# Four-column-group mix and statistics matmuls, and a head that shares image 0 between three engines

## The chip, the cores and the metric

The program runs on the 8 cores of one Trainium2 chip. The batch of 128 images is split by image: each core computes 16 of them and the cores exchange nothing. The metric is the device time of the slowest core in microseconds (us), lower is better.

## What is computed

An image is 128 channels of 48 by 48 pixels in float32. The layer normalises each image in 32 groups of 4 channels, convolves each channel with its own taps (32 centre channels with a 3x3 kernel, and 24 channels each along rows, columns and the two diagonals with 5 taps), mixes the channels with a matrix, and adds the result to its input.

```python
def _gn(v, G=32, eps=1e-5):
    ...
    m = jnp.mean(g, axis=(2, 3, 4), keepdims=True)
    s = jnp.var(g, axis=(2, 3, 4), keepdims=True)
    return ((g - m) / jnp.sqrt(s + eps)).reshape(v.shape)
...
out_cen = mix(cen2cen, yc) + mix(par2cen, yh + yv) + mix(dia2cen, yd1 + yd2)
od_cen = mix(cen2dir, yc)
out_dirs = [od_cen + mix(dir2dir, t) for t in (yh, yv, yd1, yd2)]
return jnp.concatenate([out_cen] + out_dirs, axis=1)
...
x = x + _L0_conv_ref(_gn(x), ...)
```

## The kernel before

An image is cut into NCH = 5 chunks of rows (10, 10, 10, 10, 8 rows: 480 pixels, the last 384), and T = 80 chunks are numbered through. Chunk 5m is the first of image m. float32 accuracy comes from pairs of float16 numbers: a high part and what is left over, the low part. Each chunk passes these stages:

- **Load.** SP loads an image in two halves into `images` (8 slots), `load` (L272), in steps set by `LOAD_AHEAD`.
- **Statistics.** DVE takes `bn_stats` of each chunk (`stats_piece`, L461), `channel_stats` joins them. TensorE averages over the groups with two tiny float32 matmuls into `stat_ps` (`means` L713, `variances` L718), which use the full array of 128 columns. ACT takes the root (`deviation`, L405), DVE makes scale and bias in six small steps, the last of which raises `norm_ready`. `chain_step` and `chain_steps` say in which step each piece of this chain stands.
- **Normalise.** ACT writes the normalised chunk in float32 (`normalised_chunk`, `xn`, L379) and its high part in float16 (`high_part`, L385). POOL subtracts to get the low part (`low_part`, L343). The table `normalised(t)` says how many chunks ACT has normalised before step t.
- **Stack.** Nine DMAs an image copy `split` into `stacked` (`stack_copy`, L255): channel k to four array rows, of which three hold the high, the high and the low part. Copies 0 and 1 need all five high parts, copy 2 the low parts. Three large ones go through SP's queue (a wait each on the parts), six small ones through POOL's (`stack_rest`), behind POOL's five low parts.
- **Convolve.** TensorE's `conv(t)` (L693) waits until all nine copies of the image have landed (`wait_stacked`), then runs 9 rounds of 4 matmuls; each of the 4 has 32 columns of weights and writes its own 32 partitions of `y_ps`, a column group of the array.
- **Split y.** ACT scales the result to float16 (`y_hi`, L400), DVE takes the rest (`y_lo`, L539).
- **Mix.** `mix(t)` (L704) is 3 matmuls with 128 columns of weights into `out_ps`.
- **Add and store.** DVE adds to the image (`add_residual`, L546), SP stores halves (L276).

Each engine runs its own list strictly in order; the lists are written by hand in steps t = 0 to 79. In step t TensorE runs `conv(t)`, then `mix(t - 3)`, and in two steps an image `means` or `variances`. ACT runs `y_hi(t)`, which waits for `conv(t)`, and only then normalises the chunks that `normalised` gives to step t:

```python
for t in range(T):
    ...
    y_hi(t)
    ...
    for i in range(normalised(t), normalised(t + 1)):
        normalise(i)
```

So the last chunk of image m is normalised in step 5m - 7 (m from 4 on), and conv(5m) follows seven steps behind. Ahead of the steps stands the head: images 0 to 3 have their statistics written out by hand on DVE. In it POOL normalises three chunks of image 0 and takes their low parts, DVE does the other two, and POOL issues the six small copies; ACT makes high parts alone.

## Time and profile before

| | us |
|---|---|
| median of 3 runs | 261.37 (260.6 to 261.45) |
| the profiled execution | 261.26 |
| its span on the profiled core (6, the slowest) | 259.5 |
| spans of the eight cores | 253.8 to 259.5 |
| TensorE matmul busy | 223.3 (86%) |
| VectorE (DVE) busy | 177.5 (68%) |
| ScalarE (ACT) busy | 160.9 (62%) |
| GpSimd (POOL) busy | 144.3 (56%) |
| DMA moved by the core | 67.90 MB, mean 262 GB/s |

The time is 1.8 us longer than the span: the span runs from the first to the last instruction of the core. Busy shares are averages over the whole span, so the head has to be read apart from the steady part. In rows of the profile PE is TensorE's matmul, PEld its weight load, SPq and POOLq are issues of DMAs. `x36` counts instructions, `128*32` is rows by columns of the weights, and a bracket gives the idle time before and what ended it.

### The profile page before, as it was taken

To read this page: it belongs to the slowest core of one execution; us is meant where nothing else is said; L and a number is where in the kernel's file an instruction comes from. 1 tells how busy PE (TensorE), PEld (TensorE's weight loads), DVE (VectorE), ACT (ScalarE), POOL (GpSimd) and SP (SyncE) were. 2 spreads that over 40 slices of the span, in tenths; PEclk is the share of its full clock that TensorE was granted. 3 is DMA by queue.
4 is the path that set the end of the run, shared out by engine and by line. 5 is a ranking of instruction groups with operands and counts; after the bars stand their busy time and mean duration, and the time that the engine had idled before them with its cause. 6 is when DMAs were issued, how large, how long until landed. Compare 5 with 4: busy or idle time off the path is not lost.

```text
span 259.5 us, 7832 instructions; the slowest of 8 cores (253.8 to 259.5 us)
## 1 busy us (share of the span) xinstructions
PE 223.3 (86%) x3196; PEld 112.1 (43%) x3196; DVE 177.5 (68%) x414; ACT 160.9 (62%) x252; POOL 144.3 (56%) x185
## 2 busy tenths in 40 slices
PE   0261096489999999999999999999999999999994
PEld 0221053135555454545454555545454544444441
DVE  2799449927867786868686868777778464545454
ACT  8052435726779777778686877777777777722220
POOL 9378529543576866575756575757484848350000
PEclk9996589959999999999999999999999999999999
DMA  6995904997198999797989897979593938485134
GB/s 156 289 323 169 380 3 136 354 324 258 72 308 312 312 390 335 308 326 303 316 339 311 327 318 315 319 319 327 207 332 136 333 138 314 155 313 227 60 124 182
DMA packets 21490, 67.90 MB, mean 262 GB/s; under 512 B 6480, under 2 KB 7376, under 8 KB 21456
## 3 DMA queue, kind: packets, MB, share of 16 engines
q1 hardware_dynamic: 13776, 52.66, 56.3%
q0 software_dynamic: 7680, 14.75, 17.6%
q8 instruction: 25, 0.41, 0.6%
q14 instruction: 9, 0.07, 0.1%
HBM read 19.05 MB, written 18.87 MB: 146 GB/s over the span
## 4 chain that ended last, share of the span: by engine, by line
PE 80%; DMA 6%; DVE 6%; issue 3%; POOL 2%; ACT 2%; SPq 0%; DVEq 0%; POOLq 0%; ACTq 0%
PE y_ps L693 58%; PE out_ps L704 20%; DMA stacked<-split 3%; DMA images<-x 3%; DVE piece_stats L461 1%; ACT split L385 1%; POOL stacked L255 1%; DVE spread L475 1%; PE stat_ps L713 1%; DVE y_sb L539 1%; PE stat_ps L718 1%; DVE images L546 1%; POOL split L343 1%; DVE norm_scale L498 0%; SPq L280 0%
## 5 line engine op out<-in xcount | busy, mean ns | idle before, releaser
L693 PE MATMUL y_ps<-stacked,conv_w 128*32 128x480 f16 (+1 forms) x2880 | 161.6, 367 | 13.3 <-DMA stacked<-split 8.5
L343 POOL TENSOR_TENSOR split<-xn_piece,split 128x480 f16<-128x480 f32 (+1 forms) x75 | 77.6, 1042 | 76.6 <-ACT split L385 68.3
L693 PEld LDWEIGHTS y_ps<-stacked,conv_w 128*32 128x32 f16 x2880 | 80.2, 97 | 78.0 <-issue 36.1
L539 DVE SCALAR_TENSOR_TENSOR y_sb<-y_ps,y_scale,y_sb 128x480 f16<-128x480 f32 (+1 forms) x80 | 55.5, 695 | 62.1 <-ACT y_sb L400 62.1
L400 ACT ACTIVATE y_sb<-y_ps,y_scale 128x480 f16<-128x480 f32 (+1 forms) x80 | 51.4, 643 | 67.3 <-PE y_ps L693 67.2
L385 ACT ACTIVATE split<-images,norm_bias,norm_scale 128x480 f16<-128x480 f32 (+1 forms) x80 | 60.1, 760 | 2.6 <-DVE norm_bias L503 2.6
L704 PE MATMUL out_ps<-y_sb,mix_w 128*128 128x480 f16 (+1 forms) x240 | 60.9, 364 | 0.0
L379 ACT ACTIVATE xn_piece<-images,norm_bias,norm_scale 128x480 f32<-128x480 f32 (+1 forms) x73 | 55.4, 760 | 0.0
L255 POOL DMA_DIRECT2D stacked<-split x96 | 52.2, 546 | 2.5 <-PE y_ps L693 0.4
L461 DVE BATCH_NORM_STATS2 piece_stats<-images 128x6 f32<-128x480 f32 (+1 forms) x80 | 49.4, 628 | 4.6 <-DMA images<-x 4.6
L546 DVE SCALAR_TENSOR_TENSOR images<-out_ps,images 128x480 f32<-128x480 f32 (+1 forms) x80 | 50.0, 628 | 0.0
L704 PEld LDWEIGHTS out_ps<-y_sb,mix_w 128*128 128x128 f16 x240 | 17.3, 98 | 38.9 <-issue 19.3
L713 PE MATMUL stat_ps<-chan_stats,tables 128*128 128x1 f32 x32 | 5.4, 238 | 15.0 <-DVE chan_stats L465 15.0
L405 ACT ACTIVATE std<-stat_ps,eps 128x1 f32<-128x1 f32 x16 | 4.0, 249 | 22.1 <-PE stat_ps L718 22.1
L713 PEld LDWEIGHTS stat_ps<-chan_stats,tables 128*128 128x128 f32 x32 | 6.4, 214 | 18.3 <-issue 11.2
L718 PEld LDWEIGHTS stat_ps<-spread,tables 128*128 128x128 f32 x32 | 6.2, 205 | 6.1 <-DVE spread L475 4.7
L718 PE MATMUL stat_ps<-spread,tables 128*128 128x1 f32 x32 | 5.3, 234 | 3.9 <-DVE spread L475 3.9
L324 POOL MEMSET stacked<- 128x5212 uint32 (+1 forms) x2 | 7.7, 3898 | 0.3 <-POOLq L812 0.3
L470 DVE TENSOR_TENSOR mean_gap<-chan_stats,stat_ps 128x1 f32<-128x1 f32 x16 | 2.4, 147 | 6.6 <-PE stat_ps L713 6.5
L475 DVE SCALAR_TENSOR_TENSOR spread<-mean_gap,chan_stats 128x1 f32<-128x1 f32 x16 | 6.2, 388 | 0.1
L329 POOL TENSOR_SCALAR images<-images,norm_scale,norm_bias 128x480 f32<-128x480 f32 (+1 forms) x3 | 2.6, 890 | 5.8 <-DVE norm_bias L503 5.8
L725 PE MATMUL out_ps<-stacked 128*96 128x480 f16 x12 | 5.0, 608 | 0.0
(41 smaller groups left out, 47.8 us busy)
## 6 DMA issues: line engine op xcount, KB each, us to landing
stacked<-split SPq DMA_DIRECT2D x48, 299.8 KB, 3.7
stacked<-split POOLq DMA_DIRECT2D x96, 149.9 KB, 5.1
images<-x SPq DMA_DIRECT2D x15, 720.0 KB, 9.3
out<-images SPq DMA_DIRECT2D x15, 720.0 KB, 7.3
images<-x SPq DMA_DIRECT2D x15, 432.0 KB, 7.8
out<-images SPq DMA_DIRECT2D x15, 432.0 KB, 4.4
images<-x SPq DMA_DIRECT2D x2, 480.0 KB, 5.8
out<-images SPq DMA_DIRECT2D x4, 240.0 KB, 2.1
```

What stands on the lines that cost most here:

```text
L255: eng.dma_start(stacked[SLOTS * a + copy:SLOTS * (b - 1) + copy + 1:SLOTS, e, :, BASE:BASE + SPAN], split[SLOTS * a:SLOTS * b, n, copy // ...
L343: nc.gpsimd.tensor_tensor(rows(split[:, m % NR, 1, :], at, ROWS[c]), xn(t).rearrange("p (r w) -> p r w", w=HW), rows(split[:, m % NR, 0, : ...
L379: return nc.scalar.activation(xn(t), pixels(images[:, m % XR, :], c), ACT.Identity, bias=norm_bias[:, m % 4:m % 4 + 1], scale=norm_scale[: ...
L385: nc.scalar.activation(rows(split[:, m % NR, 0, :], ROW0[c] * PITCH, ROWS[c]), px.rearrange("p (r w) -> p r w", w=HW), ACT.Identity, bias= ...
L400: nc.scalar.activation(y_sb[:, t % YS, 0, 0:n], y_ps[:, t % YR, 0:n], ACT.Identity, scale=y_scale[:, 0:1]).then_inc(y_hi_made, 1)
L461: nc.vector.bn_stats(piece_stats[:, m % 2, c, :], pixels(images[:, s, :], c)).then_inc(stats_made, 1)
L539: nc.vector.scalar_tensor_tensor(y_sb[:, t % YS, 1, 0:n], y_ps[:, t % YR, 0:n], y_scale[:, 0:1], y_sb[:, t % YS, 0, 0:n], ALU.mult, ALU.su ...
L546: nc.vector.scalar_tensor_tensor(px, out_ps[:, t % OR, 0:ROWS[c] * HW], 1.0 / Y_SCALE, px, ALU.mult, ALU.add).then_inc(added, 1)
L693: mm = nc.tensor.matmul(y_ps[WIDE * j:WIDE * (j + 1), t % YR, 0:ROWS[c] * HW], conv_w16[:, j, k, :], rows(stacked[:, m % ER, j, :], BASE + ...
L704: mm = nc.tensor.matmul(out_ps[:, t % OR, 0:n], mix_w16[:, w, :], y_sb[:, t % YS, y, 0:n], start=(k == 0), stop=(k == 2))
L713: nc.tensor.matmul(stat_ps[:, 2 * (m % 2):2 * (m % 2) + 1], group_mean, chan_stats[:, m % 2, 0:1], start=True, stop=True).then_inc(group_m ...
L718: nc.tensor.matmul(stat_ps[:, 2 * (m % 2) + 1:2 * (m % 2) + 2], group_mean, spread[:, :], start=True, stop=True).then_inc(group_var_made, 1)
```

## The change

Four things change together.

1. `mix`, `means` and `variances` issue four matmuls of 32 columns each, one for each column group, where one of 128 columns stood. The work is the same; the mode of the array is that of the convolution.
2. The head: image 0 is loaded in pieces of 1, 2 and 2 chunks and the tables through ACT's queue; POOL normalises chunks 2 and 3, ACT chunk 4, DVE 0 and 1; DVE takes the low parts of 0 to 2, POOL of 3 and 4; the six small copies of image 0 are issued by ACT; DVE's statistics of image 1 stand behind the weight tables; two of the operations on the mix weights move to ACT and two conversions to float32 go.
3. Only images 0 and 1 have hand-written statistics; the chains of images 2 and later stand in the steps (`FIRST` 4 to 2).
4. The tables of the order: `normalised`, `measured`, `chain_step`, `LOAD_AHEAD` 27 to 22. The last chunk of image m is now normalised in step 5m - 6 (m from 7), 5m - 5 (m = 4 to 6), 11 (m = 3) and 8 (m = 2; before, step 4).

```diff
@@ -74,18 +74,25 @@
 MIX_LAG, STORE_LAG = 3, 5
-NORM_FIRST, NORM_AHEAD = 10, 11
-STATS_AHEAD = 21
-LOAD_AHEAD = 27
-CHAIN_AHEAD = 17
-LATE_MEANS = (4,)
-FIRST = 4
-ON_VECTOR = 2
+NORMALISED = [10, 10, 10, 10, 10, 10, 12, 13, 14, 16, 17, 18, 20, 21, 22, 23, 25]
+NORM_AHEAD = 9
+MEASURED = [11, 13, 15, 17, 19, 20, 21, 22, 24, 25, 26, 28, 29]
+STATS_AHEAD = 18
+LOAD_AHEAD = 22
+CHAIN_STEP = {2: 1, 3: 4, 4: 8, 5: 12}
+CHAIN_AHEAD = 14
+FIRST = 2
+LOADED = 5
+ON_VECTOR = 3
...
 WARM_UP = 12
+PIECES = [(0, 0), (1, 2), (3, 4)]
@@ -213,24 +220,25 @@
-            for done, n in ((stack_loaded[m % ER], COPIES), (rest_loaded[m % ER], 2 * COPIES)):
-                eng.wait_ge(done, 16 * n * (m // ER + 1))
+            eng.wait_ge(stack_loaded[m % ER], 16 * COPIES * (m // ER + 1))
+            eng.wait_ge(first_rest_loaded if m == 0 else rest_loaded[m % ER],
+                        16 * 2 * COPIES * (m // ER + (1 if m % ER or m == 0 else 0)))
...
-            return min(T, t + NORM_AHEAD, NORM_FIRST + (t if t > 1 else 0) + max(0, t - 2 * NCH - 2) // 2)
+            return NORMALISED[t] if t < len(NORMALISED) else min(T, t + NORM_AHEAD + (1 if t >= 6 * NCH else 0))
...
-            return NCH * (FIRST + 1) if t <= NCH else min(T, t + STATS_AHEAD)
+            return MEASURED[t] if t < len(MEASURED) else min(T, t + STATS_AHEAD)
...
-            return NCH * m - CHAIN_AHEAD
+            return CHAIN_STEP[m] if m in CHAIN_STEP else NCH * m - CHAIN_AHEAD
...
-            return (3, 4, 5) if m in LATE_MEANS else (2, 4, 5)
+            return (2, 3, 4) if m < 4 else (1, 2, 3) if m == 4 else (1, 3, 4)
@@ -275,16 +283,16 @@
-            for k, (first, last) in enumerate(((0, 1), (2, 3), (4, 4))):
+            for k, (first, last) in enumerate(PIECES):
...
                 sp.dma_start(images[:, 0, a:b], x_d[0, :, a:b]).then_inc(first_loaded[k], 16)
-                if k == 1:
-                    sp.dma_start(tables[:, :], tables_in).then_inc(tables_loaded, 16)
-            for m in (1, 2, 3):
+            for m in (1, 2):
...
                     load(m, h)
+            load(3, 0)
...
                 stack_copy(sp, 0, copy, 0, stack_loaded[0])
+            load(3, 1)
@@ -301,7 +309,7 @@
                             store(m, h)
-                for m in range(FIRST + 1, B):
+                for m in range(LOADED, B):
@@ -352,11 +364,10 @@
                 pool.wait_ge(stack_zeroed[e], ZEROED[e])
-            for t in range(ON_VECTOR, NCH):
+            for t in (2, 3):
...
                 low_part(t)
-            stack_rest(0)
@@ -406,6 +417,7 @@
+            act.dma_start(tables[:, :], tables_in).then_inc(tables_loaded, 16)
@@ -419,25 +431,34 @@
+            normalised_chunk(NCH - 1).then_inc(second_xn_made, 1)
+            for copy in range(2):
+                for part in (1, 2):
+                    stack_copy(act, 0, copy, part, first_rest_loaded)
+            act.wait_ge(y_scale_made, 1)
+            nc.scalar.activation(mix_rows, mix_rows, ACT.Identity, scale=mix_inv[:, 0:1]).then_inc(mix_scaled, 1)
+            act.wait_ge(mix_scaled, 1)
+            nc.scalar.activation(mix_w16[:, 0, :], mix_rows, ACT.Identity).then_inc(mix_scaled, 1)
+            for part in (1, 2):
+                stack_copy(act, 0, 2, part, first_rest_loaded)
...
+            y_hi(0)
...
-            for t in range(NCH, NORM_FIRST):
+            for t in range(NCH, NCH + 3):
...
-            for t in range(ON_POOL, NORM_FIRST):
-                if t == NORM_FIRST - 2:
-                    deviation(FIRST - 2)
+            y_hi(1)
+            for t in range(NCH + 3, 2 * NCH):
+                high_part(t)
+            normalised_chunk(ON_POOL).then_inc(second_xn_made, 1)
+            y_hi(2)
+            for t in range(ON_POOL + 1, 2 * NCH):
...
-            act.wait_ge(y_scale_made, 1)
-            for t in range(T):
+            for t in range(EARLY_Y, T):
...
-                if t == 2:
-                    deviation(FIRST - 1)
@@ -569,10 +594,9 @@
                 link(nc.vector.tensor_tensor(tap_hi16[:], tap_scaled[:], tap_scaled[:], ALU.max))
-                link(nc.vector.tensor_tensor(tap_hi32[:], tap_hi16[:], tap_hi16[:], ALU.max))
-                link(nc.vector.tensor_tensor(tap_lo32[:], tap_scaled[:], tap_hi32[:], ALU.subtract))
+                link(nc.vector.tensor_tensor(tap_lo32[:], tap_scaled[:], tap_hi16[:], ALU.subtract))
                 hi, lo = tables[:, T_PART:T_PART + 1], tables[:, T_PART + 1:T_PART + 2]
-                link(nc.vector.tensor_tensor(tap_part[:], tap_hi32[:], spread_over(hi), ALU.mult))
+                link(nc.vector.tensor_tensor(tap_part[:], tap_hi16[:], spread_over(hi), ALU.mult))
@@ -590,11 +614,8 @@
             def part_mix():
-                w = mix_rows
-                link(nc.vector.tensor_scalar(w, w, mix_inv[:, 0:1], None, ALU.mult))
-                link(nc.vector.tensor_copy(mix_w16[:, 0, :], w))
-                link(nc.vector.tensor_copy(mix_hi32[:], mix_w16[:, 0, :]))
-                nc.vector.tensor_tensor(mix_w16[:, 1, :], w, mix_hi32[:], ALU.subtract).then_inc(mix_made, 1)
+                dve.wait_ge(mix_scaled, 2)
+                nc.vector.tensor_tensor(mix_w16[:, 1, :], mix_rows, mix_w16[:, 0, :], ALU.subtract).then_inc(mix_made, 1)
@@ -612,54 +633,22 @@
             scale_and_bias(0)
-            stats_piece(1, 0)
             dve.wait_ge(norm_ready, 1)
-            first_normalise(0)
-            first_low_part(0)
-            stats_piece(1, 1)
-            first_normalise(1)
-            stats_piece(1, 2)
-            first_low_part(1)
-            stats_piece(1, 3)
-            stats_piece(1, 4)
-            channel_stats(1)
+            for t in range(2):
+                first_normalise(t)
+                first_low_part(t)
+            first_low_part(2)
...
                 weight_table(j)
+            mix_scales()
+            for c in range(NCH):
+                stats_piece(1, c)
+            channel_stats(1)
+            part_mix()
...
             channel_spread(1)
-            for c in range(2):
-                stats_piece(2, c)
+            stats_piece(2, 0)
             scale_and_bias(1)
-            for c in range(2, NCH):
-                stats_piece(2, c)
-            channel_stats(2)
-            mix_scales()
-            part_mix()
-            channel_gap(2)
-            channel_spread(2)
-            for c in range(2):
-                stats_piece(3, c)
-            scale_and_bias(2)
-            for c in range(2, NCH):
-                stats_piece(3, c)
-            channel_stats(3)
-            stats_piece(FIRST, 0)
-            for t in range(EARLY_Y - 1):
-                y_lo(t)
-            channel_gap(3)
-            channel_spread(3)
-            stats_piece(FIRST, 1)
-            inverse(3)
-            stats_piece(FIRST, 2)
-            inverse_scaled(3)
-            newton_product(3)
-            y_lo(EARLY_Y - 1)
-            newton_cube(3)
-            stats_piece(FIRST, 3)
-            scale(3)
-            stats_piece(FIRST, 4)
-            bias(3)
@@ -701,8 +689,10 @@
                 for k, (w, y) in enumerate(((0, 0), (1, 0), (0, 1))):
-                    mm = nc.tensor.matmul(out_ps[:, t % OR, 0:n], mix_w16[:, w, :], y_sb[:, t % YS, y, 0:n],
-                                          start=(k == 0), stop=(k == 2))
+                    for j in range(TILES):
+                        own = slice(WIDE * j, WIDE * (j + 1))
+                        mm = nc.tensor.matmul(out_ps[own, t % OR, 0:n], mix_w16[:, w, own], y_sb[:, t % YS, y, 0:n],
+                                              start=(k == 0), stop=(k == 2))
@@ -710,13 +700,19 @@
                 wait(pe, norm_ready, m)
-                nc.tensor.matmul(stat_ps[:, 2 * (m % 2):2 * (m % 2) + 1], group_mean, chan_stats[:, m % 2, 0:1],
-                                 start=True, stop=True).then_inc(group_mean_made, 1)
+                for j in range(TILES):
+                    own = slice(WIDE * j, WIDE * (j + 1))
+                    mm = nc.tensor.matmul(stat_ps[own, 2 * (m % 2):2 * (m % 2) + 1], group_mean[:, own],
+                                          chan_stats[:, m % 2, 0:1], start=True, stop=True)
+                mm.then_inc(group_mean_made, 1)
...
                 pe.wait_ge(spread_made, m + 1)
-                nc.tensor.matmul(stat_ps[:, 2 * (m % 2) + 1:2 * (m % 2) + 2], group_mean, spread[:, :],
-                                 start=True, stop=True).then_inc(group_var_made, 1)
+                for j in range(TILES):
+                    own = slice(WIDE * j, WIDE * (j + 1))
+                    mm = nc.tensor.matmul(stat_ps[own, 2 * (m % 2) + 1:2 * (m % 2) + 2], group_mean[:, own],
+                                          spread[:, :], start=True, stop=True)
+                mm.then_inc(group_var_made, 1)
@@ -735,17 +731,10 @@
-                if t == 0:
-                    means(FIRST - 2)
-                    variances(FIRST - 2)
-                if t == 3:
-                    variances(FIRST - 1)
...
                     mix(i)
-                if t == 2:
-                    means(FIRST - 1)
```

ACT in the head before: `deviation` of image 1, its high parts, its float32 chunks, then the steps (y_sb rows are `y_hi`; xn_piece and split rows behind them are image 2's first chunks).

```order
L405 ACTIVATE std<-stat_ps,eps 128x1
L385 ACTIVATE split<-images,norm_bias,norm_scale 128x10x48 x4
L385 ACTIVATE split<-images,norm_bias,norm_scale 128x8x48
L379 ACTIVATE xn_piece<-images,norm_bias,norm_scale 128x480
L405 ACTIVATE std<-stat_ps,eps 128x1
L379 ACTIVATE xn_piece<-images,norm_bias,norm_scale 128x480
L379 ACTIVATE xn_piece<-images,norm_bias,norm_scale 128x384
L400 ACTIVATE y_sb<-y_ps,y_scale 128x480 x2
L379 ACTIVATE xn_piece<-images,norm_bias,norm_scale 128x480
L385 ACTIVATE split<-images,norm_bias,norm_scale 128x10x48
```

The same place of ACT's list in the change, from the copies of image 0 on.

```order
L263 DMA stacked<-split 8x4x2398 x2
L416 ACTIVATE std<-stat_ps,eps 128x1
L411 ACTIVATE y_sb<-y_ps,y_scale 128x480
L396 ACTIVATE split<-images,norm_bias,norm_scale 128x10x48 x3
L411 ACTIVATE y_sb<-y_ps,y_scale 128x480
L396 ACTIVATE split<-images,norm_bias,norm_scale 128x10x48
L396 ACTIVATE split<-images,norm_bias,norm_scale 128x8x48
...
L411 ACTIVATE y_sb<-y_ps,y_scale 128x480
L416 ACTIVATE std<-stat_ps,eps 128x1
L411 ACTIVATE y_sb<-y_ps,y_scale 128x384
L411 ACTIVATE y_sb<-y_ps,y_scale 128x480
L390 ACTIVATE xn_piece<-images,norm_bias,norm_scale 128x480
L396 ACTIVATE split<-images,norm_bias,norm_scale 128x10x48
```

`y_hi` of chunk 0 now stands ahead of image 1's high parts, and image 2's first chunk follows `y_hi(5)` (the row after the one of 384), where it followed `y_hi(1)`.

TensorE at the start of the steps before:

```order
L693 MATMUL y_ps<-stacked,conv_w 32x480 x72
L713 MATMUL stat_ps<-chan_stats,tables 128x1
L693 MATMUL y_ps<-stacked,conv_w 32x480 x36
L718 MATMUL stat_ps<-spread,tables 128x1
L704 MATMUL out_ps<-y_sb,mix_w 128x480 x3
```

and in the change:

```order
L681 MATMUL y_ps<-stacked,conv_w 32x480 x108
L705 MATMUL stat_ps<-chan_stats,tables 32x1 x4
L681 MATMUL y_ps<-stacked,conv_w 32x480 x36
L694 MATMUL out_ps<-y_sb,mix_w 32x480 x12
L713 MATMUL stat_ps<-spread,tables 32x1 x4
```

The mix goes from 3 matmuls to 12, and every matmul behind the warm-up writes one group of 32 columns.

## Rows read from the trace of the kernel before

**Rows 1.** The chain that ended last, share of the span by engine.
```profile
PE 80%; DMA 6%; DVE 6%; issue 3%; POOL 2%; ACT 2%; SPq 0%; DVEq 0%; POOLq 0%; ACTq 0%
```
**Rows 2.** The same chain in order of time: start, length, what.
```profile
23.24 8.51 DMA stacked<-split
31.89 3.36 PE y_ps L693 x27
...
48.24 4.85 issue
53.09 3.79 PE y_ps L693 x36
56.88 1.31 PE out_ps L704 x3
...
69.04 1.99 PE y_ps L693 x35
...
82.29 1.99 PE y_ps L693 x35
...
95.54 1.99 PE y_ps L693 x35
...
103.04 0.59 PE out_ps L704 x3
...
105.63 0.71 PE out_ps L704 x3
106.34 1.62 PE y_ps L693 x35
...
108.79 1.99 PE y_ps L693 x35
...
122.03 1.99 PE y_ps L693 x35
...
240.68 1.99 PE y_ps L693 x35
```
**Rows 3.** Timeline of PE: start, length, line; two convolutions; statistics.
```profile
36.38 3.93 PE L693 MATMUL y_ps<-stacked,conv_w 128*32 128x480 f16 x72
...
100.78 0.28 PE L718 MATMUL stat_ps<-spread,tables 128*128 128x1 f32 x2
100.99 2.06 PE L693 MATMUL y_ps<-stacked,conv_w 128*32 128x480 f16 x36
```
**Rows 4.** Timeline of ACT and POOL in one steady step, same columns.
```profile
137.36 0.66 ACT L400 ACTIVATE y_sb<-y_ps,y_scale 128x480 f16<-128x480 f32 x1 [0.88 <-PE y_ps L693]
...
138.60 0.77 ACT L385 ACTIVATE split<-images,norm_bias,norm_scale 128x480 f16<-128x480 f32 x1
...
147.39 0.89 POOL L343 TENSOR_TENSOR split<-xn_piece,split 128x384 f16<-128x384 f32 x1 [1.31 <-ACT split L385]
```
**Rows 5.** POOL's six copies of image 1: issues (ns, first and last start), landing.
```profile
L255 POOL DMA_DIRECT2D stacked<-split x6: 537/537/606, 39.4 to 42.2; - x6
DMA to landing us min/median/max: 2.3/8.4/10.8
```
**Rows 6.** The same of images 2, 9 and 14: issues of image 9, landings.
```profile
DMA to landing us min/median/max: 4.9/5.5/6.5
...
L255 POOL DMA_DIRECT2D stacked<-split x6: 537/538/575, 148.2 to 151.4; - x6
DMA to landing us min/median/max: 3.3/5.0/8.1
...
DMA to landing us min/median/max: 3.9/4.8/5.2
```
**Rows 7.** Timeline of the head: bias of image 0, image 0's copies.
```profile
13.92 0.16 DVE L503 SCALAR_TENSOR_TENSOR norm_bias<-stat_ps,norm_scale 128x1 f32<-128x1 f32 x1
20.37 3.41 POOL L255 DMA_DIRECT2D stacked<-split  x6
```
**Rows 8.** Busy time in a stretch; last come clock, DMA share, GB/s.
```profile
24.00:26.00 2.00, 0.00 (x0) 0.00 (x0) 1.90 (x8) 1.12 (x2) 1.04 (x2) 0.50 0.36 52
```

More of the change, by code:

```diff
@@ L136, in build @@
         mix_rows = tables[:, T_MIX:T_MIX + P]
-        mix_hi32 = sb("mix_hi32", [P, P], F32)
         mix_w16 = sb("mix_w16", [P, 2, P], F16)
@@ L145, in build @@
         tap_hi16 = sb("tap_hi16", [P, TILES, PASSES], F16)
-        tap_hi32 = sb("tap_hi32", [P, TILES, PASSES], F32)
         tap_lo32 = sb("tap_lo32", [P, TILES, PASSES], F32)
@@ L163, in build @@
         weights_made = sem("weights_made")
+        mix_scaled = sem("mix_scaled")
         mix_made = sem("mix_made")
@@ L180, in build @@
         stack_loaded = [sem(f"stack_loaded{s}") for s in range(ER)]
+        first_rest_loaded = sem("first_rest_loaded")
         rest_loaded = [sem(f"rest_loaded{s}") for s in range(ER)]
@@ L337, in low_part @@
                 pool.wait_ge(hi_made, t + 1)
-                if t < ON_POOL:
-                    pool.wait_ge(first_xn_made, t + 1 - ON_VECTOR)
-                elif t < NORM_FIRST:
-                    pool.wait_ge(second_xn_made, t + 1 - ON_POOL)
+                if t in (2, 3):
+                    pool.wait_ge(first_xn_made, t - 1)
+                elif t == NCH - 1:
+                    pool.wait_ge(second_xn_made, 1)
+                elif t < ON_POOL:
+                    pool.wait_ge(first_xn_made, 3 + t - NCH)
+                elif t < 2 * NCH:
+                    pool.wait_ge(second_xn_made, 2 + t - ON_POOL)
                 at = ROW0[c] * PITCH
@@ L456, in stats_piece @@
                 if m == 0:
-                    if c % 2 == 0:
-                        dve.wait_ge(first_loaded[c // 2], 16)
+                    for k, (first, _) in enumerate(PIECES):
+                        if c == first:
+                            dve.wait_ge(first_loaded[k], 16)
                 elif c in (HALVES[0][0], HALVES[1][0]):
@@ L527, in first_low_part @@
             def first_low_part(t):
-                dve.wait_ge(dve_xn_made, t + 1)
+                if t < 2:
+                    dve.wait_ge(dve_xn_made, t + 1)
+                else:
+                    dve.wait_ge(first_xn_made, 1)
                 dve.wait_ge(hi_made, t + 1)
@@ L671, in _ @@
                 chain(t, 2)
-                if t >= EARLY_Y:
-                    y_lo(t)
+                y_lo(t)
                 chain(t, 3)
```

## The prediction

> **What bounds the kernel now.** I read the shares of the chain first, then the chain in order of time, and from there the timelines of the engines it passes through. 80% of the chain is TensorE [rows 1]. From image 2 on it is TensorE without a hole: images start 13.25 us apart (95.54 to 108.79) and so on to the last at 240.68 [rows 2]. In the head it is something else: conv(0) starts at 31.89, after 8.5 us for the copies of image 0, and conv(5) at 53.09, after 4.85 us of idleness for those of image 1 [rows 2]. So two questions decide: how short can TensorE's period of an image get, and does each image's stack of nine copies still land in time when it is.
>
> **The pair of convolution and mix.** In the steady part a pair costs 1.99 + 0.71 = 2.70 us, with 384 pixels in the convolution 1.62, in the mix 0.59. Four convolutions of 1.99, one of 1.62, four mixes of 0.71 and one of 0.59 are 13.01 us, and the two statistics of the image make up the 0.24 to 13.25 [rows 2]. Two convolutions in a row, with the second's waits between them, take 3.93 us where one alone takes 2.06 [rows 3]: nine more rounds in 1.87, 0.208 a round, and nothing at the boundary. Twelve such rounds are 2.49, so the pair is now 0.21 longer than its rounds. The only thing that distinguishes its boundaries is the change between 32 and 128 columns. The change takes it away: pair 2.49, pair with 384 pixels 0.8 of that, 1.99, image 4 x 2.49 + 1.99 = 11.95. The four-group statistics are in no row. A present one occupies 0.21 from its start to the next convolution [rows 3]. Nothing is the lower bound, four times 0.21 the upper (if its four groups went one after another); I take 0.21, the same two passes side by side, as the four groups of a convolution run. **Period: 11.95 + 0.42 = 12.37 us,** 0.88 less, with bounds of 11.95 and 13.6.
>
> TensorE: Matmul & The Clock Gate (the Trainium skill, Part 3, what overlaps) speaks against it: a weight load overlaps a running matmul only when the row group differs, and the four groups here share their rows. By it twelve rounds would show their loads and the pair would gain nothing; that is rival 3. The convolution's 0.208 a round does not agree with it.
>
> **From the last high part to the stack.** When ACT has made the last high part of an image, POOL takes the low part (0.89) [rows 4], then issues six copies, of which the last starts 2.8 to 3.2 us after the first, and the slowest of which lands 5.2 (image 14), 6.5 (image 2), 8.1 (image 9) and 10.8 us (image 1) after its issue [rows 5, 6]. That is 0.9 + 2.9 + D with D from 5.2 up. A change removes nothing of it. What it changes is how much TensorE work covers it. Before, the last chunk of image m is normalised in step 5m - 7: seven steps less ACT's share (0.66 for `y_hi`, 0.7 each for `xn` and high part, some 1.9 in all from the convolution's end [rows 4]), 14.4 us of cover. In the change it is step 5m - 6 at a period of 12.37: five pairs, a mix and two statistics, 13.0, less 1.9, so **11.1 us** of cover. For m = 4 to 6 it is step 5m - 5, a pair less; for m = 3 step 11, for m = 2 step 8, where only conv(9) and two mixes are left. There the cover is gone, and TensorE waits, whatever D is.
>
> I take D = 5.3, near image 14: while TensorE waits the step lists stand still, no stores and few loads are issued, and the DMA engines have little else. So 9.1 us from the last high part to landed.
>
> **Head.** The bias of image 0 is ready at 14.1 [rows 7], and nothing in the change moves it by more than 0.3 (three load pieces for the same bytes; one tap conversion less). ACT then makes five high parts and one float32 chunk at 0.68 each, to 18.1, and issues four copies to 20.2. Before, POOL began its six at 20.37 [rows 7]. ACT waits for `y_scale` (DVE: low parts to 18.9, weight tables to 20.4, scales to 21.2), splits the mix weights and issues the last two, the last from 22.3. With about 5 us to land **conv(0) starts at 27.3**, 4.6 earlier. It runs at half clock like now (3.36 [rows 2]; granted clock 0.50 [rows 8]), to 30.7. But ACT's list now has `y_hi(0)` ahead of image 1's high parts: from 30.7 three `y_hi`, five high parts and three `xn` are 7.1 us, to 37.9, POOL's last low part ends at 39.5. POOL issues image 1's copies from 39.5, just where it does now (39.4 [rows 5]); the gain of conv(0) ends there. The last starts at 42.4 and lands at **47.7 = conv(5)**, 5.4 earlier than 53.09, since two image halves instead of three are loaded beside it. TensorE has then been idle since 40 and starts at half clock: 3.79 for the convolution and 1.31 for the mix [rows 2].
>
> **The images after it.** From conv(5): its end is +3.8, `y_hi` and two chunks on ACT +7.2, mix and conv(6) end by then, then one chunk behind each of conv(6), (7), (8), the last high part of image 2 at +14.3. conv(10) = 47.7 + 14.3 + 9.1 = 71.1 (now 69.0). TensorE is free at 65: idle 6, half clock again. Image 3's last high part: 3.8 + 1.3 + 1.9 for conv(10), mix, conv(11), then 3.3 for `y_hi` and two chunks, +10.3: conv(15) = 90.5 (now 82.3). Idle 4.6, half clock. Image 4's: +3.8 + 3.3 = 7.1: conv(20) = 106.7 (now 95.5). TensorE waits 1.4. Image 5's: 1.9 + 1.95 = 3.85: conv(25) = 119.7 (108.8), conv(30) = 132.6 (now 122.0). From image 7 on the cover of 11.1 exceeds 9.1: nine periods of 12.37 are 111.3, and two landings like image 9's (0.9 + 3.2 + 8.1 = 12.2) cost 1.1 less some slack each, 1.8. conv(75) = 245.7 (now 240.7). From there to the end it takes 18.8 now and 1.3 less with shorter pairs: 263.2. **Sum: the span goes from 259.5 to 263.2; the profiled time of 261.26 is 1.8 above its span and stands at the median (261.37), so 265 us.** As a bill: head -5.4, five early images +16.1, nine steady ones -5.7, end -1.3, together +3.7.
>
> Costed at nothing: the two mix operations on ACT (it waits for y_scale anyway; uncovered, 0.5 on conv(0)), means(m) one step nearer to its `channel_stats` (0.2 to 0.3 of slack; if missed, as much per image on TensorE), loads five steps later (a load then has six steps, 14.8 us, against landings of about 9; late ones would stop DVE and `y_lo`).
>
> **Rivals.**
> 1. *Landings are quick while TensorE waits.* The copies' fastest landing is 2.3 [rows 5]; with D = 3.7, halfway to 5.2, the starts are 46.1, 67.9, 85.7, then 100.5 (TensorE's own pace), 112.9, 125.2; nine periods and the end give 254.0, **256 us, faster**. For it: DVE and the DMA engines stand still in those waits. Against: even the last images, without loads, have a slowest landing above 5 [rows 6]. A microsecond of D moves the end by 5.2, so it decides for faster below D = 4.6. In the head, DMA carried 52 GB/s with share 0.36 over 24 to 26 us, with POOL's copies outstanding and DVE busy 1.90 of 2.00 [rows 8]. SBUF — State Buffer (the Trainium skill, the "DVE blocks DMA" trap) says that some DVE operations keep GpSimd from writing the descriptors of its DMAs; the row agrees, and an idle DVE would favour this rival.
> 2. *Landings as long as in the same images now:* 10.8 for image 1 and 6.5 for the next [rows 5, 6]. Starts 53.2, 77.8, 98.4, 115.8, 130.0, 144.1: **276 us**. Against: less is loaded beside them.
> 3. *The pair does not shrink:* the 0.21 belongs to the weights or to the semaphores, period 13.25. Early images +1.6, nine periods +6.2, end +1.3: **274 us**. Against it stands the boundary of two convolutions, which has both and costs nothing [rows 3].
> 4. *Image 0's copies are no faster from ACT than from POOL:* 11.4 us from first issue (20.4) to landed (31.9) [rows 2, 7], begun at 18.1: conv(0) at 29.5, everything 2.2 later, **267 us**. Trainium Kernel Development and Optimization (the Trainium skill, Key Constraints) has it that issuing from several engines only saves issue time, which is this case.
>
> **How the numbers follow.** Forecast 0.40, rival 1 0.33, rival 2 0.12, rival 3 0.05, rival 4 0.10. A difference under 0.3% (0.8 us) can't be told from none. Between D = 4.8 and 4.5 lies "same", 0.06. Faster takes rival 1 and a little of the forecast's low side: 0.34. Slower: 0.60. The range goes from 253 (rival 1 with statistics that cost less) to 272 (towards rivals 2 and 3, whose ends are left out, 0.17).
>
> **What the profile after would show.** Pairs: mixes in the chain of 0.6 and pairs of 2.49, image starts 12.4 apart late in the run; 13.2 would be rival 3. conv(0) at 27 and conv(5) at 48. Idle TensorE of 6 to 8 us ahead of conv(5) and conv(10), 4 to 5 ahead of conv(15), each ended by a stack copy and followed by a half-clock convolution; the slowest landing of POOL's copies tells forecast, rival 1 and rival 2 apart. Wrong altogether if conv(10) starts by 66 or TensorE shows no idle time behind conv(5): then ACT's order does not hold image 2 back as I read it.

## The result, and the profile after

The changed kernel takes **299.44 us** (median of 4 runs, 298.04 to 300.92) beside 261.41 us for the kernel before on the same chip: ratio 1.146, 95% interval [1.140, 1.153]. Slower was forecast, but at 265.0 us with 272 as the upper end, so the direction was right and the size was not. Among the repeated executions of this and the following kernels, one each of e2, e7, e8 and e12 fell in a slower state in which one die takes longer at a lower granted clock; the medians below include it (without it they are 303.7, 247.7, 266.6 and 285.1), the ratios leave it out. The profiled core (1, the slowest) has a span of 296.2 us; the eight lie between 289.7 and 296.2. TensorE's matmuls are busy 217.2 us of it (73%; before 86%), so TensorE works a little less and waits much more.

The shares of the chain that ended last, to be read against [rows 1]:

```profile
PE 58%; DMA 14%; issue 12%; ACT 7%; DVE 6%; ACTq 2%; SPq 1%; POOL 0%; DVEq 0%; POOLq 0%
```

The same chain in order of time, to be read against [rows 2]:

```profile
23.39 9.09 DMA stacked<-split
32.61 3.81 PE y_ps L681 x36
...
49.76 6.63 issue
56.40 3.82 PE y_ps L681 x35
...
99.60 1.80 issue
...
116.64 4.91 issue
121.55 3.79 PE y_ps L681 x36
...
128.69 7.38 DMA stacked<-split
136.07 4.52 issue
140.59 3.79 PE y_ps L681 x33
...
159.27 3.40 PE y_ps L681 x36
...
168.00 0.49 PE out_ps L694 x12
168.48 1.87 PE y_ps L681 x36
...
185.36 2.10 issue
```

conv(0) starts at 32.61, later than before in spite of the new head; conv(5) at 56.40, conv(10) at 80.0, conv(15) at 101.4, and conv(20), conv(25) and conv(30) at 121.55, 140.59 and 159.27. Six images in a row begin with a wait for the stack. "issue" there is the end of such a wait: the copies' landing comes in parts, and the chain shows the part that it can attribute as DMA. From image 7 on the waits are short, but the images still start 11.9 to 15.8 us apart, 13.1 in the mean, where 12.4 was forecast. Two convolutions and their mixes in the steady part, TensorE's timeline:

```profile
172.22 0.91 PE L694 MATMUL out_ps<-y_sb,mix_w 128*32 128x480 f16 x12
172.83 2.18 PE L681 MATMUL y_ps<-stacked,conv_w 128*32 128x480 f16 x36
174.67 0.95 PE L694 MATMUL out_ps<-y_sb,mix_w 128*32 128x480 f16 x12
175.28 2.21 PE L681 MATMUL y_ps<-stacked,conv_w 128*32 128x480 f16 x36
```

The lengths shown overlap now, so the starts count. From convolution to convolution it is 175.28 - 172.83 = 2.45 us, where it was 2.70.

What the copies wait for is seen on SP's queue and in POOL's six copies of image 4. First SP's issues, then POOL's issues with their landings:

```profile
108.59 1.83 SPq L263 DMA_DIRECT2D stacked<-split  x3
110.48 1.39 SPq L284 DMA_DIRECT2D out<-images  x1
111.92 0.91 SPq L280 DMA_DIRECT2D images<-x  x1
113.51 0.83 SPq L284 DMA_DIRECT2D out<-images  x1
114.38 1.33 SPq L280 DMA_DIRECT2D images<-x  x1
```
```profile
L263 POOL DMA_DIRECT2D stacked<-split x6: 537/537/578, 109.4 to 112.3; - x6
...
DMA to landing us min/median/max: 3.5/5.5/9.2
```

In the seven microseconds from SP's first copy of image 4, SP also issues two stores and two loads of image halves. POOL's last copy lands 9.2 us behind its issue at 112.3, at 121.5, and conv(20) starts at 121.55. So the DMA engines are full while TensorE is idle. Busy time in two stretches, columns as in [rows 8]: the wait ahead of conv(20), and the convolution behind it:

```profile
116.70:121.50 4.80, 0.00 (x0) 0.00 (x0) 3.12 (x9) 1.36 (x3) 1.49 (x2) 0.72 0.94 298
121.60:125.40 3.80, 3.80 (x40) 1.75 (x44) 0.00 (x0) 0.00 (x0) 0.00 (x0) 0.50 0.31 119
```

DMA share 0.94 at 298 GB/s with TensorE at zero; then a granted clock of 0.50, that is 1.2 GHz, for the convolution that follows the wait.

### The profile page after: what moved, and what is told of

Read it like the earlier page. It is cut to its first block, busy times and chain, and to the rows that moved or that the text cites. A ratio compares the mean times of both kernels' runs of the same rounds, so it can differ in the third digit from the quotient of the medians.

```text
span 296.2 us, 9653 instructions; the slowest of 8 cores (289.7 to 296.2 us)
## 1 busy us (share of the span) xinstructions
PE 217.2 (73%) x4108; PEld 157.9 (53%) x4108; DVE 180.4 (61%) x411; ACT 162.5 (55%) x255; POOL 139.0 (47%) x177
## 3 DMA queue, kind: packets, MB, share of 16 engines
q1 hardware_dynamic: 13632, 52.49, 51.3%
## 4 chain that ended last, share of the span: by engine, by line
PE 58%; DMA 14%; issue 12%; ACT 7%; DVE 6%; ACTq 2%; SPq 1%; POOL 0%; DVEq 0%; POOLq 0%
PE y_ps L681 45%; PE out_ps L694 12%; DMA stacked<-split 11%; ACT split L396 3%; DMA images<-x 3%; ACT y_sb L411 2%; ACTq L263 2%; ACT xn_piece L390 2%; DVE images L571 1%; DVE y_sb L564 1%; DVE piece_stats L483 1%; SPq L284 1%; DVE newton L515 1%; POOL split L355 0%; DVE norm_scale L520 0%
## 5 line engine op out<-in xcount | busy, mean ns | idle before, releaser
L681 PE MATMUL y_ps<-stacked,conv_w 128*32 128x480 f16 (+1 forms) x2880 | 175.0, 382 | 49.6 <-issue 42.8
L681 PEld LDWEIGHTS y_ps<-stacked,conv_w 128*32 128x32 f16 x2880 | 111.3, 100 | 88.4 <-issue 66.4
L694 PE MATMUL out_ps<-y_sb,mix_w 128*32 128x480 f16 (+1 forms) x960 | 70.0, 368 | 0.5 <-issue 0.3
L263 POOL DMA_DIRECT2D stacked<-split x90 | 48.9, 546 | 2.5 <-issue 0.3
L694 PEld LDWEIGHTS out_ps<-y_sb,mix_w 128*32 128x32 f16 x960 | 41.6, 100 | 12.8 <-issue 4.9
L705 PE MATMUL stat_ps<-chan_stats,tables 128*32 128x1 f32 x128 | 3.9, 179 | 22.0 <-DVE chan_stats L487 22.0
L705 PEld LDWEIGHTS stat_ps<-chan_stats,tables 128*32 128x32 f32 x128 | 3.3, 112 | 26.5 <-DVE chan_stats L487 14.7
L520 DVE SCALAR_TENSOR_TENSOR norm_scale<-newton 128x1 f32<-128x1 f32 x16 | 9.9, 617 | 0.1
L713 PEld LDWEIGHTS stat_ps<-spread,tables 128*32 128x32 f32 x128 | 5.3, 114 | 3.6 <-DVE spread L497 2.9
L713 PE MATMUL stat_ps<-spread,tables 128*32 128x1 f32 x128 | 4.4, 174 | 2.3 <-DVE spread L497 2.3
```

The source lines that it names most:

```text
L263: eng.dma_start(stacked[SLOTS * a + copy:SLOTS * (b - 1) + copy + 1:SLOTS, e, :, BASE:BASE + SPAN], split[SLOTS * a:SLOTS * b, n, copy // ...
L520: nc.vector.scalar_tensor_tensor(norm_scale[:, m % 4:m % 4 + 1], newton[:, 3:4], -0.5, newton[:, 1:2], ALU.mult, ALU.add).then_inc(newton_ ...
L681: mm = nc.tensor.matmul(y_ps[WIDE * j:WIDE * (j + 1), t % YR, 0:ROWS[c] * HW], conv_w16[:, j, k, :], rows(stacked[:, m % ER, j, :], BASE + ...
L694: mm = nc.tensor.matmul(out_ps[own, t % OR, 0:n], mix_w16[:, w, own], y_sb[:, t % YS, y, 0:n], start=(k == 0), stop=(k == 2))
L713: mm = nc.tensor.matmul(stat_ps[own, 2 * (m % 2) + 1:2 * (m % 2) + 2], group_mean[:, own], spread[:, :], start=True, stop=True)
```

## The experiments

Each was timed beside the kernel before on its own chip (medians of before 260.98 to 262.05).

| experiment | us, median | ratio to before, 95% interval |
|---|---|---|
| e1: before + groups | 253.95 | 0.969 [0.964, 0.973] |
| e11: before + groups in the mix alone | 255.85 | 0.982 [0.976, 0.987] |
| e2: change, full array again | 303.92 | 1.160 [1.155, 1.164] |
| e6: before + late `normalised` alone | 298.39 | 1.142 [1.136, 1.147] |
| e3: change, chunks normalised earlier | 272.95 | 1.044 [1.039, 1.049] |
| e4: change, loads 3 and 4 held | 295.82 | one run |
| e8: e3 and e4 together | 267.53 | 1.027 [1.020, 1.034] |
| e9: change, few stores | 285.96 | one run |
| e12: change, loads and stores held | 285.21 | 1.087 [1.080, 1.095] |
| e5: e1, few stores | 243.66 | one run |
| e10: before, few stores | 260.95 | 1.000 [0.997, 1.002] |
| e7: e1, loads held | 247.86 | 0.948 [0.945, 0.951] |

### Which part of the change costs: e1, e2, e6

e1 is the kernel before with part 1 of the change and nothing else (`means` and `variances` in the same way as the mix):

```diff
-                    mm = nc.tensor.matmul(out_ps[:, t % OR, 0:n], mix_w16[:, w, :], y_sb[:, t % YS, y, 0:n], ...)
+                    for j in range(TILES):
+                        own = slice(WIDE * j, WIDE * (j + 1))
+                        mm = nc.tensor.matmul(out_ps[own, t % OR, 0:n], mix_w16[:, w, own], y_sb[:, t % YS, y, 0:n], ...)
```

> The kernel before with the four-group mix and statistics and nothing else. Theory A (the loss comes from the order tables, the groups are a gain): image period 12.3 us instead of 13.25, no idle TensorE behind image 2, since the old tables leave 13.5 us of cover; 244 to 248 us. Theory B (four groups make TensorE or what it waits for slower): 261 us or more, period 13.25 or more.

Measured: 253.95 us, 8.1 less than before, and between the two expectations (244 to 248, or 261 and more). The groups are a gain. Sixteen images with five pairs each, 0.22 shorter, should give 17; where the rest stayed is the part on e5 below.

e2 is the opposite: the change with that diff undone in all three places.

> The changed kernel with mix and statistics back in one matmul over the whole array. Theory A: wherever a stack copy ends TensorE's wait the pair's length costs part of what it costs elsewhere; 303 to 311 us, idle times ahead of conv(5), conv(10) and so on still there, a little shorter. Theory B: faster than 299, towards 285.

Measured: 303.92 us, 4.5 more than the change. The groups gain there too, but less than the 8.1 of e1. That fits the six images that begin when a copy lands, and not when TensorE is free: a shorter pair ahead of such a wait only makes the wait longer.

e6 is the kernel before with the change's table of `normalised` and nothing else:

```diff
+NORMALISED = [10, 10, 10, 10, 10, 10, 12, 13, 14, 16, 17, 18, 20, 21, 22, 23, 25]
...
-            return min(T, t + NORM_AHEAD, NORM_FIRST + (t if t > 1 else 0) + max(0, t - 2 * NCH - 2) // 2)
+            return NORMALISED[t] if t < len(NORMALISED) else min(T, t + 9 + (1 if t >= 6 * NCH else 0))
```

> The kernel before with the table of normalised chunks of the change, and nothing else: old head, old statistics, full-array mix, old loads. Theory A (the late normalisation alone uncovers the stack copies): idle TensorE ahead of conv(10), conv(15), conv(20) of 8, 7 and 5 us and half-clock restarts, 285 to 300 us. Rival (the loss needs the late statistics or the later loads): 262 to 270 us.

Measured: 298.39 us, 37 more than before and within 1.1 us of the change. **One table by itself makes a loss as large as the whole change's.** It is not all that costs: e2, which has the same table, the same full array and the rest of the change (head, statistics, loads), takes some 5 us more than e6, about what the groups give back. e6's chain has the same waits as the change, here those ahead of conv(15) and conv(20):

```profile
90.81 6.79 DMA stacked<-split
97.60 4.27 issue
101.87 3.79 PE y_ps L694 x36
...
117.54 4.25 issue
```

### Is it the lateness of the chunks: e3, e8

e3 is the change with the last chunk of image 2 normalised in step 4, as before, where the change has 8, and those of images 3 to 6 one step earlier than in the change (10, then 5m - 6), which is one step later than before. From image 7 on it is the table of the change:

```diff
-NORMALISED = [10, 10, 10, 10, 10, 10, 12, 13, 14, 16, 17, 18, 20, 21, 22, 23, 25]
-NORM_AHEAD = 9
+NORMALISED = [10, 10, 10, 10, 10, 15, 15, 15, 15, 17, 18, 20, 21, 22, 23, 25, 25]
+NORM_AHEAD = 10
...
-            return NORMALISED[t] if t < len(NORMALISED) else min(T, t + NORM_AHEAD + (1 if t >= 6 * NCH else 0))
+            return NORMALISED[t] if t < len(NORMALISED) else min(T, t + NORM_AHEAD)
```

> The changed kernel with image 2 normalised in step 4 and all later images about one step earlier (m from 3). Theory A: conv(10) at about 71 us instead of 80, without idle time ahead of it, waits of images 3 to 6 shorter by a period step of 2.5 each or gone; 265 to 278 us. Theory C (the copies are late because the DMA queues are full whatever the order): no more than 5 us faster than 299, the slowest landings grow instead.

Measured: 272.95 us, 26.5 less than the change. conv(10) starts at 70.6, conv(15) at 88.5, conv(20) at 102.0; conv(5) stays at 54.6, since the table does not touch image 1. This is the prediction's mechanism seen from its other side.

e8 adds the repair of the head from e4 (below) to e3.

> The change with both repairs: the earlier table of e3 and SP's loads of 3 and 4 held back behind the landing of image 0's copies as in e4. If waits on stack copies are all that the change lost, the two repairs add up where they do not touch: e3 gave 272.95 and e4 3.6 less than the change, so 267 to 270, with conv(0) at 27 and conv(5) at 49 to 51; images 2 to 5 are still late by the list of the head, so TensorE still waits ahead of conv(10), (15). Rival: with conv(0) early the head is no longer behind anything, and the whole goes below 255.

Measured: 267.53 us, at the lower edge of what was expected, conv(0) at 27.2 and conv(5) at 49.0, conv(10) at 65.0 and conv(15) at 83.6. Both repairs count, and the rest stays slower than before: the list of the head still lets TensorE wait 6.1 us ahead of conv(5) and 5.1 ahead of conv(15) ("issue" in its chain).

### What makes the landings long: e4, e9, e12

In the head of the change ACT issues the six small copies of image 0, and SP three loads between them, as the two queues' timelines show:

```profile
17.62 4.40 ACTq L263 DMA_DIRECT2D stacked<-split  x4
...
22.59 1.54 ACTq L263 DMA_DIRECT2D stacked<-split  x2
```
```profile
20.00 3.32 SPq L280 DMA_DIRECT2D images<-x  x3
```

e4 holds these three loads back until image 0's copies have landed:

```diff
                 stack_copy(sp, 0, copy, 0, stack_loaded[0])
+            sp.wait_ge(first_rest_loaded, 16 * 2 * COPIES)
             load(3, 1)
```

> The changed kernel, but SP holds the loads of image 3's second half and of image 4 until the six small copies of image 0 have landed. Theory D (the 9 us landing of image 0's last copies comes from the three loads issued beside them): slowest landing of the last copies 4 to 6 us, conv(0) at 28 to 29 instead of 32.6. Rival (the copies are slow by themselves from ACT's queue): conv(0) stays at 31 to 33.

Measured: 295.82 us in one run, with conv(0) at 27.21. In its chain the last copy of image 0 takes

```profile
23.69 3.38 DMA stacked<-split
```

where the change has 9.09 for it. With the loads away ACT's copies are as quick as the prediction took them (27.3), and what the loads cost comes out as 5.4 us at conv(0). The gain is still 5.1 at conv(5) (51.3 against 56.4), although image 1's slowest landing is 9.0 there: the three held loads have landed by 36.1, before POOL's first copy of it at 39.3, but the next two are issued beside it, at 40.0 and 41.2. At the end 3.6 us are left; where the rest goes no run shows.

e9 is the change with every stored half but those of the last image cut to its first row of 48 pixels. Most of the output is not written, in e9 as in e5 and e10.

```diff
-                sp.dma_start(half(out_d[m, :, :], h), half(images[:, m % XR, :], h)).then_inc(...)
+                sp.dma_start(half(out_d[m, :, :], h)[:, 0:HW], half(images[:, m % XR, :], h)[:, 0:HW]).then_inc(...)
```

> The changed kernel with each stored half cut to its first row of 48 pixels (the last image whole), so most of the output is not written. Theory F (the slowest landing of POOL's copies is 9 us because the stores and loads of the same step are queued beside them): slowest landings of images 4 to 11 at 5 to 6.5 us instead of 6.5 to 10, total stack waits shorter by 15 us or more, 275 to 283 us. Rival (landings are slow by POOL's own descriptor work): within 4 us of 299.

Measured: 285.96 us in one run, 3 above the first expectation's range. Image 4's slowest landing falls from 9.2 to 7.6, not to 5.3: the stores are a part of it.

e12 leaves all the work in and only changes when it is issued. For images 1 to 6 SP waits for POOL's copies before its next load or store:

```diff
                 stack_copy(sp, 1, copy, 0, stack_loaded[1])
+            sp.wait_ge(rest_loaded[1], 16 * 2 * COPIES)
...
                         stack_copy(sp, m, 2, 0, stack_loaded[m % ER])
+                        if m < 7:
+                            sp.wait_ge(rest_loaded[m % ER], 16 * 2 * COPIES * (m // ER + (1 if m % ER else 0)))
```

> The change, with SP made to wait, for images 1 to 6, until POOL's six copies have landed before it issues the next load or store; the head is left as it is, and nothing is left out of the work. If the transfers of whole halves beside the copies are what lengthens their landing, the slowest landing of images 1 to 6 falls from 6.4 to 9.4 towards the 5.3 of the prediction, conv(5) starts at 53 instead of 56.4, the intervals up to conv(30) lose 1 to 4 us each, and the time falls to 281 to 287. Rival: the copies' own 1.8 MB an image set the landing, or the transfers held back come down on the next image: landings stay above 7 and the time within 5 us of 299.

Measured: 285.21 us, inside the first range. POOL's copies of images 1, 3, 4 and 7 (core 7, the quickest of this execution with a span of 272.7; the slowest has 285.4):

```profile
L263 POOL DMA_DIRECT2D stacked<-split x6: 537/537/745, 44.7 to 47.6; - x6
DMA to landing us min/median/max: 2.9/3.2/3.4
...
L263 POOL DMA_DIRECT2D stacked<-split x6: 537/537/575, 83.9 to 86.8; - x6
DMA to landing us min/median/max: 2.9/4.6/6.0
...
L263 POOL DMA_DIRECT2D stacked<-split x6: 537/537/578, 100.9 to 103.7; - x6
DMA to landing us min/median/max: 3.5/3.9/4.5
...
L263 POOL DMA_DIRECT2D stacked<-split x6: 537/537/575, 138.7 to 141.6; - x6
DMA to landing us min/median/max: 7.0/8.4/10.8
```

The slowest landing of image 1 goes from 8.6 to 3.4, of image 3 from 7.4 to 6.0, of image 4 from 9.2 to 4.5, of images 5 and 6 from 9.4 and 9.1 to 6.6 and 7.3. The other cores agree: image 1 has 3.3 to 3.5 and image 4 4.4 to 5.6 on all eight. It is the transfers of halves beside the copies that make D long.

24 us of the loss stay, and not all of it is missing cover. conv(30) starts at 138.1 to 142.0 on the eight cores, where the change has 153.2 to 160.0 and the forecast, moved by the 5.3 us that conv(0) is late, 137.9. All starts up to there lie within some 4 us of the forecast's so moved: the prediction's sum comes out once D is near what it took. The rest is lost behind it: image 7 is the first that is not held back, and its slowest landing is now 10.5 to 11.3 us (5.9 to 8.6 in the change), so part of what was held comes down there, as the rival of the expectation said.

### Where the rest of the groups' gain went: e5, e10, e11, e7

e1's chain has no wait for a copy after conv(5), but "issue" in the middle of convolutions, where no semaphore is waited for. Two of seven such pieces of over half a microsecond behind 60 us:

```profile
88.49 1.77 issue
...
127.58 1.06 issue
```

Around them the records of the DMA queues show a packet of the instruction queue. All seven end 2.3 to 2.6 us after such a packet of 16 KB starts, and each lies 125 or 126 matmuls, or a multiple of it, behind the one before. The queues in the windows 87.8 to 88.8 and 126.2 to 127.2:

```profile
q8 instruction: 1, 0.02, 5.5%
...
q8 instruction: 1, 0.02, 6.0%
```

e5 is e1 with the stores cut as in e9; e10 is the same cut in the kernel before, as its control.

> The old kernel with four groups, as in e1_groups_alone, and each stored half cut to its first row of 48 pixels (the last image is stored whole), so most of the output is not written. Theory E (the holes of 0.4 to 2 us inside convolutions, every 125 or 126 matmuls, are late fetches of 16 KB of TensorE's instructions, delayed by the DMA traffic): fewer and shorter holes, under 3 us in sum instead of 7 to 12, 242 to 246 us. Rival (they have to do with the four groups or the array itself): the same 9 to 13 holes and 7 to 12 us.

> The kernel before, with each stored half cut to its first row of 48 pixels except in the last image, so most of the output is not written. It is the control for e5 and e9. If stores cost time only by delaying instruction fetches and stack copies, little is to be had here, since before loses 1.3 to 3.5 us in holes and 1.8 to 5.5 in stack waits: 256 to 260. If stores slow the steady part in another way too (SBUF reads beside the matmuls), the period of 13.25 shrinks and the time falls below 254.

Measured: e5 243.66 us in one run, within its first range; e10 260.95, outside both of its ranges (256 to 260, and below 254). The holes and waits that e10's expectation wanted to save are not there: from 60 us on TensorE is busy without a break on seven of the eight cores before, and for 179.6 of 180 us on the eighth. So the stores cost the kernel before nothing (ratio 1.000), and e1 ten microseconds. Busy time from 60 us on, columns as in [rows 8], of before, of e1 and of e5:

```profile
60.00:240.00 180.00, 180.00 (x2711) 90.40 (x2701) 126.98 (x295) 130.04 (x208) 107.76 (x143) 1.00 0.81 286
```
```profile
60.00:240.00 180.00, 172.91 (x3595) 142.37 (x3591) 129.24 (x299) 131.63 (x211) 107.70 (x142) 1.00 0.82 289
```
```profile
60.00:230.00 170.00, 169.54 (x3581) 143.55 (x3573) 128.86 (x299) 130.81 (x210) 107.60 (x142) 1.00 0.63 210
```

Before, TensorE has no hole in 180 us. e1 has 7.1 us of them (4.0 to 8.0 on the eight cores), and e5 does nearly the same number of matmuls (3581 and 3595) in 170 us instead of 180, with 0.5 us of holes (0 to 1.0). e5's images start 12.03 us apart. The holes need both the quick supply that 12 short matmuls a mix ask for (4108 matmuls in all; the page of e1 counts 33 instruction packets, that of before 25) and full DMA queues. That each hole waits for a late instruction packet is not shown: it rests on their standing together in time, and no run moved a packet by itself.

e11 has groups in the mix alone, and statistics over the full array.

> Before with the mix alone in four groups, statistics with 128 columns. If the cost lies in the switch between 32 and 128 columns (about 0.1 us each way), each of the two statistics of an image now has a switch on both sides and costs about 0.3 of the path instead of the 0.06 of four groups: 0.3 to 0.5 us an image more than e1, 5 to 8 us in all, 258 to 262. If the gain of the pair belongs to the mix matmul itself and the statistics are hidden either way, it is within 1.5 of e1's 253.95.

Measured: 255.85 us, outside both ranges, though by 0.4 us of the second. The statistics in its chain:

```profile
99.25 0.31 PE stat_ps L720 x2
...
106.62 0.31 PE stat_ps L715 x2
```

An undisturbed image period is 12.76 us (conv(20) at 94.10 to conv(25) at 106.86), 0.73 above e5's 12.03: 0.36 for each statistic, as expected of the switch. Over the run it gives back most of that, since its slower TensorE has fewer holes: 3.1 us (176.86 busy of the same 180; 0.4 to 3.4 on the eight cores) where e1 has 7.1. So the mechanism held, and the total did not show it.

e7 is e1 with the idea of e4: SP holds its loads until the copies of images 0 and 1 have landed.

```diff
+            sp.wait_ge(rest_loaded[0], 16 * 2 * COPIES)
             load(4, 0)
             load(4, 1)
             for copy in range(COPIES):
                 stack_copy(sp, 1, copy, 0, stack_loaded[1])
+            sp.wait_ge(rest_loaded[1], 16 * 2 * COPIES)
```

> The old kernel with four groups, and SP holds the loads of image 4 until image 0's small copies have landed, and those of images 5 and 6 until image 1's have. Theory D: conv(0) at 27 to 28 instead of 31.5, conv(5) at 43 to 46 instead of 52.4, and no wait of DVE for image 5: 245 to 248 us. Rival (the held loads come late for the statistics of images 4 and 5 or pile up later): 251 to 256 us.

Measured: **247.86 us, the best of all versions with the whole work**, 5.2% under before and 17% under the change. conv(0) starts at 25.5 and conv(5) at 41.3 on its slowest core; of the 11.1 us gained there against e1 (52.4), a new wait of 4.3 ahead of conv(10) takes a part back:

```profile
55.06 4.31 issue
59.37 3.63 PE y_ps L695 x36
```

POOL's six copies of image 0 in e7, which has the head of before:

```profile
L255 POOL DMA_DIRECT2D stacked<-split x6: 537/538/747, 19.6 to 22.5; - x6
DMA to landing us min/median/max: 2.8/3.0/3.4
```

With the loads held the old head brings conv(0) to 25.2 to 26.8 on the eight cores, the new head (e4) to 26.8 to 27.6. So nothing here shows a gain of the new head's division of image 0: what makes conv(0) late with the old head (31.5 in e1, 25.5 in e7) is for the most part the loads that SP issues beside POOL's copies.

## Why the prediction was right or wrong

**The pair: right; the undisturbed period nearly.** A pair was forecast at 2.49 and is 2.45 to 2.48 (1.87 + 0.61 in the chain). The statistics were taken at 0.21 each, 0.42 for both. They cost less: e5's images start 12.03 us apart, and the last ones, behind which no statistics are left, 11.80 and 11.91 (conv(65) to conv(75)), which leaves 0.1 to 0.2. So the undisturbed period was forecast 0.3 too long. Rival 3 falls. The rule of TensorE: Matmul & The Clock Gate (the Trainium skill, Part 3), by which weight loads of one row group would not hide, does not agree with the run: 36 matmuls of a convolution and 12 of a mix, all on the same rows, take twelve rounds of 0.205.

**The lost cover: right.** That the last high part comes too late, and that every image from 2 to 6 then waits for its stack, was the reason given, and e6 shows that nothing else is needed for it. How long each of these waits lasts is the next point. The times on ACT and POOL were right almost to a tenth: from conv(0) to POOL's first copy of image 1 12.2 were forecast and 12.26 measured (32.61 to 44.87).

**The step that failed is D = 5.3, with its reason** ("while TensorE waits the step lists stand still, no stores and few loads are issued"). SP's list does not stand still: it is behind the others by its own waits, and as soon as the high parts are made it passes on from the three stack copies to the stores and loads that stand behind them. The wait of TensorE is thus a time of nearly full DMA engines (0.94). D was 8.6, 6.4, 7.4, 9.2, 9.4 and 9.1 for images 1 to 6. For image 1 the prediction even named the two halves loaded beside the copies, and took 5.3 all the same. e12, which makes SP stand still in those waits, is the condition that the prediction took for granted, and there D is 3.3 to 8.2 on the eight cores, and the starts up to conv(30) follow the forecast.

| start of | forecast | after | difference |
|---|---|---|---|
| conv(0) | 27.3 | 32.6 | 5.3 |
| conv(5) | 47.7 | 56.4 | 8.7 |
| conv(10) | 71.1 | 80.0 | 8.9 |
| conv(15) | 90.5 | 101.4 | 10.9 |
| conv(20) | 106.7 | 121.6 | 14.9 |
| conv(25) | 119.7 | 140.6 | 20.9 |
| conv(30) | 132.6 | 159.3 | 26.7 |
| end of span | 263.2 | 296.2 | 33.0 |

The bill of the 33 us: conv(0) 5.3; D above 5.3 in images 1 to 6 3.3 + 1.1 + 2.1 + 3.9 + 4.1 + 3.8 = 18.3; half-clock convolutions at conv(20) and conv(25), 3.79 each where 1.9 was taken, together 3.8 for the high parts of images 5 and 6 behind them; the nine later images 5.1 (conv(30) to conv(75) at 277.5 is 118.2 against 113.1: conv(30) itself, 3.40 where 1.9 was taken, landings of up to 10.1 and holes); the end 1.2. That is 33.7; the list of image 2 was 0.8 quicker than forecast.

**Half-clock convolutions at too few places.** They were forecast where TensorE would be idle for long, at conv(0) to conv(15). conv(20) and conv(25) were to wait 1.4 us at most. Since D was longer they wait 4.9 and 4.5 in "issue" alone, and each wait then makes the next convolution 1.9 us longer, and with it ACT's list, the high parts, and the next stack. conv(30) is still slow with 3.40. It is a loss that feeds itself until the cover outgrows it.

**conv(0), a landing too.** ACT's order was right, and e4 gives 27.2 for 27.3. The missed item is SP's loads of images 3 and 4 beside the copies. That ACT issues them instead of POOL does not matter by itself (e4 and e7): the 4.6 us that the prediction put down to the new head hang on the loads, with either head. The number of rival 4 (29.5) was nearer, but by its reason, only the issue time saved, the landing would have stayed as it was: from ACT's first issue to landed it took 14.9 us (17.6 to 32.5), not 11.4.

**Rivals 1 and 2.** Rival 1 had 0.33 and fell with the same sentence as the forecast: there is no quiet time in those waits. Where there is, landings as quick as it wanted do occur (3.4 in e7's image 0 and in e12's image 1). DVE did not hold them up: in the wait ahead of conv(20) it was busy 3.12 of 4.80 us, and the DMA engines had a share of 0.94. Rival 2 was right in kind, landings as long as before, but took them by image number (10.8, then 6.5), where the long ones follow what SP issues beside them; with D = 9 from image 4 on its time of 276 would have grown too.

## What to carry to other kernels

Before a wait is costed with a "quiet" landing, list what every queue's engine will issue the moment the awaited data's producer is done; a list that does not wait for the idle engine sends its bulk transfers exactly then. A transfer on the path and bulk transfers without haste belong in an order, by a wait on a semaphore if need be: in the head that alone was worth 6 us (e1 to e7). But what is held comes down later, as image 7 of e12 shows, so look where it lands. And an edit of TensorE's modes and a table of lateness should be tried apart, since the one gained 3% and the other lost 14%.

## What the hardware showed that was not expected

Holes of up to 1.77 us in TensorE's work without any semaphore, the seven longest each beside an instruction packet: 7.1 us of 180 in e1, 0.5 of 170 with the stores cut, 3.1 of 180 with 0.36 us more work at each statistic. Cutting the mix into four times as many matmuls costs TensorE's timeline nothing while the DMA engines have room (e5), and brings holes when they are full (e1); that it is the supply of instructions is the likely reading, not a shown one. And ten microseconds of stores that cost the slower kernel nothing (e10) cost the quicker one all of them (e1 to e5, one run).
